# Layer 1 of a cross network: pairs packed in six full tiles and one of leftovers in three roles

**Profiler page.** One profiled execution on the slowest core, in us unless ns is written; L12 is line 12 of the kernel. 1 busy time (PEld: TensorE's weight loads), 2 busy tenths in 40 slices (PEclk: granted clock), 3 DMA queues, 4 the chain that ended last, 5 costly groups with the idle time before them and its releaser, 6 DMA issues.

```text
span 656.2 us, 11214 instructions
## 1 busy us (share of the span) xinstructions
PE 636.5 (97%) x2940; PEld 501.2 (76%) x2940; DVE 552.8 (84%) x1384; ACT 507.4 (77%) x1723; POOL 455.5 (69%) x416
## 2 busy tenths in 40 slices
PE   3989999999999999999999999999999999999998
PEld 1666757777778878788777888878777888888887
DVE  3798879799998988898899888979799898987880
ACT  1666758788888788788888878878887887878971
POOL 7775886979887786876878687777779774552320
PEclk9999999999999999999999999999999999999999
DMA  4654358231405050240504214050321405000000
GB/s 117 147 130 105 90 149 238 46 103 29 120 14 135 4 140 8 40 110 12 138 3 91 57 33 116 8 141 3 71 78 24 124 9 137 2 4 2 2 0 1
DMA packets 64909, 45.65 MB, mean 70 GB/s; under 512 B 36437, under 2 KB 47647, under 8 KB 64846
## 3 DMA queue, kind: packets, MB, share of 16 engines
q1 hardware_dynamic: 54335, 40.25, 23.1%
q0 software_dynamic: 5120, 1.32, 2.6%
q10 hardware_dynamic: 5391, 3.37, 1.8%
HBM read 38.47 MB, written 5.22 MB: 67 GB/s over the span
## 4 chain that ended last, share of the span: by engine, by line
PE 81%; DVE 9%; POOL 4%; issue 3%; ACT 2%; DMA 1%; DVEq 0%; POOLq 0%; ACTq 0%
PE ybank L555 18%; PE ybank L557 18%; PE ybank L556 18%; PE l1bank L514 7%; PE aux L603 5%; PE gbank L531 5%; DVE scaled L1040 4%; DVE added L1046 2%; PE l1bank L507 2%; PE l1bank L505 2%; PE l1bank L506 2%; ACT prod L790 1%; PE gbank L448 1%; POOL pairs L390 1%; POOL rows L379 1%
## 5 line engine op out<-in xcount | busy, mean ns | idle before, releaser
L790 ACT ACTIVATE prod<-ybank,x0pos 128x128 f32<-128x128 f32 x1536 | 416.9, 387 | 56.6 <-DVE added L1046 33.5
L555 PE MATMUL ybank<-w2h,x1h 128*128 128x512 f32 (+1 forms) x640 | 263.5, 412 | 3.9 <-DVE x1l L958 2.3
L557 PE MATMUL ybank<-w2h,x1l 128*128 128x512 f32 (+1 forms) x640 | 247.0, 386 | 0.0
L556 PE MATMUL ybank<-w2l,x1h 128*128 128x512 f32 (+1 forms) x640 | 246.7, 385 | 0.0
L1040 DVE SCALAR_TENSOR_TENSOR scaled<-ybank,x0pos,scaled 128x128 f32<-128x128 f32 x704 | 198.6, 341 | 49.5 <-PE ybank L557 49.3
L379 POOL DMA_INDIRECT rows<-in_table,ids x150 | 172.9, 1153 | 38.0 <-issue 33.4
L398 POOL TENSOR_TENSOR both<-scaled,added 128x512 f32<-128x512 f32 x63 | 81.7, 1297 | 124.3 <-DVE added L1046 124.2
L1046 DVE TENSOR_TENSOR added<-prod,added 128x512 f32<-128x512 f32 x192 | 155.5, 810 | 3.8 <-ACT prod L790 1.6
L555 PEld LDWEIGHTS ybank<-w2h,x1h 128*128 128x128 f32 x640 | 120.2, 188 | 37.2 <-DVE scaled L1040 8.1
L556 PEld LDWEIGHTS ybank<-w2l,x1h 128*128 128x128 f32 x640 | 120.3, 188 | 25.1
L557 PEld LDWEIGHTS ybank<-w2h,x1l 128*128 128x128 f32 x640 | 120.1, 188 | 23.4
(11 more groups left out here) (102 smaller groups left out, 389.2 us busy)
## 6 DMA issues: line engine op xcount, KB each, us to landing
pairs<-x0t SPq DMA_DIRECT2D x90, 234.0 KB
x0t<-x0per SPq DMA_DIRECT2D x45, 78.0 KB
factor<-x0t SPq DMA_DIRECT2D x45, 78.0 KB
gram<-in_f ACTq DMA_DIRECT2D x3, 832.0 KB, 6.1
rows<-in_table,ids POOLq DMA_INDIRECT x150
pairs<-x0t SPq DMA_DIRECT2D x15, 156.0 KB
x0diag<-x0pos SPq DMA_DIRECT2D x120, 10.0 KB
bounce<-rows SPq DMA_DIRECT2D x15, 80.0 KB, 1.6
```

What stands on the lines that cost most here:

```text
L555: nc.tensor.matmul(out, x1h[:, p, pos], high, start=True, stop=False)
L556: nc.tensor.matmul(out, x1h[:, p, pos], low, start=False, stop=False)
L557: nc.tensor.matmul(out, x1l[:, p, pos], high, start=False, stop=True).then_inc(y_ready, 1)
L790: done = nc.scalar.activation(prod[:, n % PRODS, j * M:(j + 1) * M], ybank[q % RING][:, j * M:(j + 1) * M], ACT.Copy, scale=x0pos[:, p, i, ...
```

**Old kernel.**

| | us |
|---|---|
| median of 3 runs (lowest, highest) | 657.74 (657.15, 658.97) |
| profiled execution, its own time | 657.96 |
| its span in the profile | 656.2 |
| TensorE matmul busy | 636.5 (97%) |
| VectorE busy | 552.8 (84%) |
| ScalarE busy | 507.4 (77%) |
| GpSimd busy | 455.5 (69%) |
| granted TensorE clock, mean | 1.00 |

**Task.**

```python
e = jnp.stack([tbl_0[ids[:, 0]], ..., tbl_38[ids[:, 38]]], axis=1)   # 512 x 39 x 16
x0 = xk = e
for W in (f0, f1, f2):
    g = xk.shape[1]                                  # 39, then 128, 128
    z = jnp.einsum('bfd,bgd->bfgd', x0, xk).reshape(b, f * g, d)
    cur = jnp.einsum('bpd,pm->bmd', z, W)            # f0: 1521 x 128
    outs.append(cur)
    xk = cur
z = jnp.sum(jnp.concatenate(outs, axis=1), axis=-1)
h = jnp.maximum(jnp.concatenate([z, dense_ctx], axis=1) @ W_top1 + b_top1, 0.0)
h = jnp.maximum(h @ W_top2 + b_top2, 0.0)
y = h @ W_top3
```

**Modification.** The 780 pairs are packed in another way: six tiles (four of 126 rows, two of 117) and 42 pairs left over. The leftovers stand in the seventh tile (REST, k = 6) three times, as rows 0 to 41, 42 to 83 and 84 to 125, with a factor of their own, `rest_factor`. In groups 0 to 3 its first 42 rows are one fp32 product, as before. From group 4 on, tiles 0, 2 and 4 are split into three products as before, and REST takes one fp32r product: a table `roles` makes its three copies high, high and low of the pairs, against high, low and high of the weights. The low parts now lie in the memory of `pairs` and `w1`, `split_h` has two buffers, and the fold on GpSimd works in place in `scaled` (its buffer `both` is gone), with VectorE waiting for the fold of two tiles before to have ended. Per group there are six small writes more into `x0t`, one load of the factor more, and one load of `rest_factor`. At the start TensorE makes one more selection (two for REST, one shifted copy less), ScalarE one more copy.

```diff
-NS = (F0 + 1) // 2
-SPT = 3
-NK = -(-NS // SPT)
-PAIR_ROWS = [F0 * len(range(k, NS, NK)) for k in range(NK)]
-FACTOR_START = [-NK * j % F0 for j in range(SPT)]
+SHIFTS = [9, 30, 19, 20, 1, 2]
+FACTOR_START = [9, 6, 3, 0]
+TAIL = 9
+ROWS = 3 * F0 + TAIL
+NK = len(SHIFTS) + 1
+REST = NK - 1
+REST_RUNS = [(9, 18, 21), (9, 28, 11), (29, 9, 10)]
+NR = sum(n for *_, n in REST_RUNS)
+ROLES = 3
+FP32_ROWS = [ROWS] * 4 + [ROWS - TAIL] * 2 + [NR]
+PAIR_ROWS = [ROWS] * 4 + [ROWS - TAIL] * 2 + [ROLES * NR]
...
-SPLIT_FROM, SPLIT = 4, [0, 2, 4, 6]
-HIGH_BEFORE, LOW_BEFORE = 0, 1
-W1_SPLIT_IN = 6
+SPLIT_FROM, FULL = 4, [0, 2, 4]
+SPLIT = FULL + [REST]
+HIGH_BEFORE, LOW_BEFORE = (0, 3), (1, 4)
+W1_SPLIT_IN, W1_LOW_IN = 6, GT * (SPLIT_FROM - 1) - 1
...
             def to_pairs(group, first, n):
...
+                for side in range(2):
+                    at = PER + side * NR
+                    for run in REST_RUNS:
+                        a, m = run[side], run[2]
+                        sp.dma_start(t["x0t"][p][at:at + m, cols],
+                                     x0per[a:a + m, p, some, :].rearrange("p b d -> p (b d)")).then_inc(x0t_in[p], 16)
+                        at += m
...
+                sp.dma_start(pairs[0:ROLES * NR, p, REST, cols], rest_of(p, 1, cols)).then_inc(shifted_in[p][REST], 16)
...
+            def load_rest_factor(group):
+
+                sp.wait_ge(*multiplied(group - 1, REST))
+                sp.dma_start(rest_factor[:], rest_of(group % 2, 0, slice(0, 512))).then_inc(rest_in, 16)
...
             def unit0():
...
-                for k in range(NK):
-                    nc.tensor.matmul(ybank[k // 2][0:SPT * F0, k % 2 * n:(k % 2 + 1) * n],
-                                     shift[:, k:k + SPT * F0], x0, start=True, stop=True).then_inc(shifted_full, 1)
+                for k, start in enumerate(SHIFTS):
+                    nc.tensor.matmul(ybank[k // 2][0:ROWS, k % 2 * n:(k % 2 + 1) * n],
+                                     shift[:, start:start + ROWS], x0, start=True, stop=True).then_inc(shifted_full, 1)
+                pe.wait_ge(pick_step, 2 * len(REST_RUNS))
+                nc.tensor.matmul(aux[0:NR, 0:n], pick[0], x0, start=True, stop=True).then_inc(shifted_full, 1)
...
             def layer1(group, ks):
...
                     if group >= SPLIT_FROM and k in SPLIT:
-                        i = SPLIT.index(k)
+                        n, i, split = PAIR_ROWS[k], SPLIT.index(k), split_index(group, k)
+                        pe.wait_ge(split_low, split + 1)
+                        if k == REST:
+                            pe.wait_ge(w1_rest_ready, 1)
+                            last = nc.tensor.matmul(l1bank[:], w1h[0:n, i, :], pairs_low[0:n, p, k, :],
+                                                    start=False, stop=True)
+                            continue
                         pe.wait_ge(w1l_ready, 1)
-                        pe.wait_ge(split_low, split_index(group, k) + 1)
-                        nc.tensor.matmul(l1bank[:], w1h[0:n, i, :], split_h[0:n, :], start=(k == 0), stop=False)
-                        nc.tensor.matmul(l1bank[:], w1l[0:n, i, :], split_h[0:n, :], start=False, stop=False)
-                        last = nc.tensor.matmul(l1bank[:], w1h[0:n, i, :], split_l[0:n, :],
-                                                start=False, stop=(k == NK - 1))
...
+                        nc.tensor.matmul(l1bank[:], w1h[0:n, i, :], split_h[0:n, split % 2, :], start=(k == 0), stop=False)
+                        nc.tensor.matmul(l1bank[:], w1l[0:n, k, :], split_h[0:n, split % 2, :], start=False, stop=False)
+                        nc.tensor.matmul(l1bank[:], w1h[0:n, i, :], pairs_low[0:n, p, k, :],
+                                         start=False, stop=False).then_inc(split_used, 1)
...
             def low(group, k):
...
+                if k == REST:
+
+                    if group == SPLIT_FROM:
+                        dve.wait_ge(roles_in, 16)
+                    nc.vector.scalar_tensor_tensor(out=pairs_low[0:n, group % 2, k, :], in0=h, scalar=roles[0:n, 0:1],
+                                                   in1=whole, op0=ALU.mult, op1=ALU.add).then_inc(split_low, 1)
...
             def tile(T):
...
-                dve.wait_ge(joined, T + 1)
+                if T > 1:
+
+                    dve.wait_ge(x2_ready, T - 1)
```

More of the change, by code:

```diff
@@ L90 @@
     PPAIRS_IN.update({T0 - 2: (group, [2]), T0 - 1: (group, [4]), T0: (group, [5, 6])})
-SPLIT_IN = {T: (group, k) for T, (group, ks) in LAYER1_IN.items() for k in ks if group >= SPLIT_FROM and k in SPLIT}
+SPLIT_IN = {T: [(group, k) for k in ks if k in SPLIT] for T, (group, ks) in LAYER1_IN.items() if group >= SPLIT_FROM}
 LAST_L1 = {T: group for T, (group, ks) in LAYER1_IN.items() if ks[-1] == NK - 1}
@@ L152, in build @@
         wt1d, denseT, y = beside[64:64 + D, 0:512], beside[64:64 + D, 512:512 + B], beside[96:97, 0:B]
-        factor = sb("factor", [SPT * F0, 2, 512])
-        pairs = sb("pairs", [SPT * F0, 2, NK, 512])
+        factor = sb("factor", [ROWS, 2, 512])
+        rest_factor = sb("rest_factor", [ROLES * NR, 512])
+        with nc.sbuf_tensor("pairs", [ROWS, 2, NK, 512], fp32) as pairs:
+            pass
+        pairs_low = sb("pairs_low", [ROWS, 2, NK, 512], fp32r)
         x0pos = sb("x0pos", [128, 2, GT, FP])
@@ L158, in build @@
         x1l = sb("x1l", [M, 2, 512], fp32r)
-        w1 = sb("w1", [SPT * F0, NK, M])
+        with nc.sbuf_tensor("w1", [ROWS, NK, M], fp32) as w1:
+            pass
+        w1l = sb("w1l", [ROWS, NK, M], fp32r)
         w2h = sb("w2h", [M, F0, M], fp32r)
@@ L182, in build @@
         at_start = h1[:].rearrange("p k b -> p (k b)")
-        shift, shift_factor = at_start[:, 0:PER], at_start[:, PER:PER + SPT * F0]
+        shift, shift_factor = at_start[:, 0:PER], at_start[:, PER:PER + ROWS]
+        pick = [at_start[:, PER + ROWS + NR * side:PER + ROWS + NR * (side + 1)] for side in range(2)]
         unit_rows = h2[:].rearrange("p k b -> p (k b)")[:, 0:UNIT_GATHERS * D].rearrange("p (k d) -> p k d", d=D)
[L185 to L188, removed]
+        split_h = sb("split_h", [ROWS, 2, 512], fp32r)
+        w1h = sb("w1h", [ROWS, len(SPLIT), M], fp32r)
+        roles = sb("roles", [ROLES * NR, 2])
         ident = sb("ident", [128, 128])
@@ L293, in spread_unit @@
                     to_pairs(0, first, n)
+                    cols = slice(first * D, (first + n) * D)
+                    sp.dma_start(rest_factor[:, cols], rest_of(0, 0, cols)).then_inc(rest_in, 16)
             def to_pairs(group, first, n):
@@ L299, in to_pairs, with rest_of @@
                 for start in range(0, PER, F0):
[L300 to L303, removed]
+                    sp.dma_start(t["x0t"][p][start:start + F0, cols],
+                                 x0per[0:F0, p, some, :].rearrange("p b d -> p (b d)")).then_inc(x0t_in[p], 16)
+                for side in range(2):
[5 more added lines that the diff above has]
+                        at += m
+                sp.wait_ge(x0t_in[p], from_unit1(group, 16 * X0T_WRITES))
                 for j, start in enumerate(FACTOR_START):
-                    sp.dma_start(factor[j * F0:(j + 1) * F0, p, cols], t["x0t"][p][start:start + F0, cols]
+                    m = min(F0, ROWS - j * F0)
+                    sp.dma_start(factor[j * F0:j * F0 + m, p, cols], t["x0t"][p][start:start + m, cols]
                                  ).then_inc(factor_in[p], 16)
-                for k in range(NK):
-                    sp.dma_start(pairs[0:PAIR_ROWS[k], p, k, cols], t["x0t"][p][k:k + PAIR_ROWS[k], cols]
+                for k, start in enumerate(SHIFTS):
+                    sp.dma_start(pairs[0:PAIR_ROWS[k], p, k, cols], t["x0t"][p][start:start + PAIR_ROWS[k], cols]
                                  ).then_inc(shifted_in[p][k], 16)
+                sp.dma_start(pairs[0:ROLES * NR, p, REST, cols], rest_of(p, 1, cols)).then_inc(shifted_in[p][REST], 16)
+            def rest_of(p, side, cols):
+                at = PER + side * NR
+                return t["x0t"][p][at:at + NR, cols].unsqueeze(0).broadcast_to([ROLES, NR, cols.stop - cols.start])
+            def load_rest_factor(group):
+                sp.wait_ge(*multiplied(group - 1, REST))
+                sp.dma_start(rest_factor[:], rest_of(group % 2, 0, slice(0, 512))).then_inc(rest_in, 16)
             def spread(group):
@@ L356, in _ @@
                 diagonal(group)
+                if group + 1 < NGROUPS:
+                    load_rest_factor(group + 1)
                 if group + 2 < NGROUPS:
@@ L385, in multiply_pairs @@
                 p = group % 2
-                pool.wait_ge(factor_in[p], from_unit1(group, 16 * SPT))
+                pool.wait_ge(factor_in[p], from_unit1(group, 16 * len(FACTOR_START)))
                 for k in ks:
@@ L389, in multiply_pairs @@
                     pool.wait_ge(shifted_in[p][k], from_unit1(group, 16))
```

(89 more changed lines are left out.)

71 lines of the change are left out of this document (43 added, 28 removed).

**After the run.** Change in run time: +2.8%.

| | before | after |
|---|---|---|
| median, us | 658.26 (4 runs) | 676.47 (4 runs; 675.33 to 676.88) |
| ratio to before, 95% interval | | 1.0275 (1.0255 to 1.0296) |
| profiled execution, its own time | 657.96 | 676.88 |
| its span | 656.2 | 675.1 |

What follows compares the result with a forecast made beforehand. The prediction took TensorE to bound the kernel nearly everywhere from about 24 us. Its terms, -5.5 + 1.4 + 0.5 = -3.6 us, gave 654.1 us; it predicted 654.0 us, range 651.8 to 656.6.

Steps and rivals of the forecast that it cites:

- TensorE sets the pace, and two products of 0.23 us less in 12 groups are 5.5 us: From about 24 us, TensorE bounds nearly everywhere; one split tile's three products become one in groups 4 to 15: -5.5 us.
- About three of the twelve savings are lost where VectorE sets the pace, leaving 4.1 us: Stretches without layer-3 and MLP products, one every 16 tiles, each hold one of four shortened slots: 1.4 us lost.
- one stretch that the forecast had named: Where a chunk's slots hold no layer-3 or MLP products: TensorE has least to do, VectorE sets the pace.
- VectorE keeps as many passes: ScalarE, VectorE and GpSimd keep as many passes over 512 columns as before; no time was added for this.
- The start costs 0.5 us: one more selection, one more copy: Before the first products: nine TensorE selections for eight, 0.45 us; the leftovers' copy on ScalarE perhaps 0.1 us.
- The fold in place on GpSimd, and the later release of its buffer, have slack: In each tile GpSimd's fold ends some 3 us after its start, with most of a tile left; no cost.
- The additional DMA has slack: The additional DMA was said to have slack and got no term in the sum.
- The strongest way to the other side: pairs that land too late, 0.5 us in each group, 661 us: Serial embedding queue delays pairs, TensorE stands perhaps 0.5 us in each of 14 groups: 661 us; slower given 0.07.

**Why the prediction was wrong.**

The forecast was 654.0 us (651.8 to 656.6); measured were 676.5 us.

**The main cause.** Two loads that the change adds per group read the 42 leftover rows of DRAM three times in one transfer, with the three roles as outermost dimension. Such a transfer moves 68 to 71 GB/s with the 16 DMA engines 0.18 to 0.25 busy, where the pairs' loads of the kernel before move 253 GB/s at a share of 0.80 (131 to 134 us). Loads and writes issued behind it in the same queue wait for it: an 80 KB write on which the next group hangs took 8.6 us and not 1.6 us. With the same bytes as one transfer per role, nothing else altered, the kernel took 667.8 us for 676.5 us, and 659.25 us for 669.7 us where the 1 KB table of the second cause was loaded early. So the form alone costs 8.7 to 10.5 us of the 18.2 us. That the slow transfer is carried by three engines is read from the share (3/16 = 0.19) and from the packets: three of them were under way at nearly every moment, and of the 128 packets of the 80 KB write just 24 (3/16) had to wait, for some 6 us. The Trainium skill, page "DMA: Bandwidth & Descriptors", section "Rules for kernel authors", says so of "a leading zero-stride broadcast of c copies": it stays on at most c engines. The trace agrees, with c = 3 and a share of 0.18 and 0.19.

**The second cause, nearly as large.** The 1 KB table that tells the roles apart is loaded behind the embeddings of group 3 in a queue that works in order, and VectorE asks for it in tile 6. VectorE stood 19.8 us for it, and TensorE 13.9 us behind VectorE. With the table loaded at the start the kernel took 669.7 us; with its use moved to tile 10 and the load left in place 670.4 us (one run); with both causes removed 659.25 us against 659.23 us for the kernel before (ratio 0.9995, 0.9985 to 1.0006). The old kernel, given that load and that wait and nothing else, took 664.6 us in its one run, 6.3 us more, of which 4.8 us arose in the tile that waits.

Now the steps of the forecast:

- *TensorE sets the pace, and two products of 0.23 us less in 12 groups are 5.5 us.* Right in price: the slot after, with one fp32 and one fp32r product, costs 1.09 us, and the folds (GpSimd's last step in each tile, the landmark here) gain some 0.48 us in each group where TensorE sets the pace. That it sets the pace nearly everywhere does not hold for the beginning after the change: TensorE was busy 88.2 of the first 121.7 us, where the kernel before had 84.8 of 101.1 us up to the same fold.
- *About three of the twelve savings are lost where VectorE sets the pace, leaving 4.1 us.* Held in size: between tiles 17 and 62, which hold eleven of the twelve, the kernel after gains 4.3 us on the one before, and three of the eleven, at tiles 30, 42 and 46, bring only 0.06 to 0.12 us. In one stretch that the forecast had named VectorE was busy 9.5 and 9.8 us of 10; it is now busy 9.97 and 9.79 (347 to 367 us), and this is where tile 30 gains its 0.06 us.

```profile
347.00:357.00 10.00, 9.83 (x44) 7.79 (x43) 9.97 (x26) 8.57 (x29) 7.28 (x7) 1.00 0.27 78
357.00:367.00 10.00, 9.85 (x42) 7.48 (x41) 9.79 (x25) 9.09 (x32) 7.64 (x7) 1.00 0.02 2
```

- *VectorE keeps as many passes.* True in count, not in time: the operation that forms the leftovers' part takes 1.24 to 1.27 us in each of its 12 uses, 15.0 us in all. The subtraction it replaces took 0.68 us in eight of its 12 uses and 1.24 to 1.26 us in the other four, 10.4 us in all. So this operation gives VectorE 4.6 us more to do; what that costs the kernel was not measured.
- *The start costs 0.5 us: one more selection, one more copy.* The traces bear this out as far as they can tell. In the changed kernel with only 42 rows of leftovers, not three copies, loaded in groups 0 to 3 and the table early (657.75 us), the folds of tiles 0 to 2 come 0.5 us later than before. The old kernel with the late table added, which is the kernel before in this stretch, has 0.33 us there in its trace, so differences of this size also come between two executions. What the forecast left out comes later: the same kernel with 42 rows lags 0.5 us at tile 9 and 3.0 us at tile 14. Of the 2.6 us between them, 1.2 us are a wait of VectorE in tile 14 for the pairs of the next group, the same queue again (from group 4 on this kernel has the three-role loads); the other 1.4 us (tiles 10 and 11) were not traced to a cause.

```profile
DVE pairs L1063 <- DMA pairs<-x0t: 1.2, 1, 1.2
```

- *The fold in place on GpSimd, and the later release of its buffer, have slack.* Held: no wait of VectorE after the change is put down to GpSimd.
- *The additional DMA has slack.* This is the step that failed. It was judged by what the engines do: GpSimd and VectorE had slack in steady state. The queue that loads was costed only as a risk, at 0.5 us per group, and its new loads not at all. What slack it has in the first 120 us does not lie where the table needs it: in before it stood free from 72.2 to 81.3 us, ahead of the rows of group 3. After, these rows came into it at 88.2 us, their steps took until 107.0 us with the three-role loads among them, and VectorE needed a value behind them at 96.1 us. The forecast did not mention the new table at all, though the change loads it behind the third group and uses it in tile 6.
- *The strongest way to the other side: pairs that land too late, 0.5 us in each group, 661 us.* The right mechanism, a serial queue, with the wrong place and size: nothing is lost after tile 14, and 23.2 us before it, 15.0 us of them in one tile.

Why 4.3 us of real gain end in no gain even when both causes are removed: the lag of the first 17 tiles takes it back. In the kernel with 42 rows, 3.0 us of lag at tile 17 less 3.7 us won up to tile 62 leave -0.7 us, and the ratio of the timed runs is 0.9995. In the kernel with a transfer per role it is 6.8 us less 4.2 us, in the slowest of its ten runs (660.6 us); its median is 659.25 us. Why its lag is already 5.2 us at tile 2 in this trace, where the same kernel with the late table has 0.9 us, is open.

**What to carry to other kernels.**

Cost an added load by three things: its bytes, its outermost dimension, and who stands behind it in its queue. A broadcast over a few copies was cheaper here as one transfer per copy; other forms were not tried. Even a small constant goes ahead of the first bulk transfer of its queue, or its first use goes behind the moment when the queue has surely reached it; to find that moment, read the issue times of the queue in the trace of before and set them beside the tile in which the new wait stands.

**What the runs showed of the hardware that was not expected.**

- A transfer's form slows other transfers: while one with an outermost dimension of 3 was under way, an 80 KB write behind it took 8.6 us at a DMA share of 0.18 to 0.28. Of its 128 packets 104 had started within 1 us of its issue, and the last 24 waited some 6 us more. Idle DMA engines did not help it.
- A 1 KB load took 8.9 us from issue to the instruction that waited for it, right behind 1.7 MB of pairs, with the DMA share at 0.88 (103 to 117.3 us).
- In a gap of 13.9 us without a matmul the granted clock fell (mean 0.63 from 103 to 117.3 us). It was 0.51 in the 3 us behind the gap, close to the lower of the two levels (1.2 GHz), and 1.00 again from 121 us on (after; columns as above):

```profile
103.00:117.30 14.30, 0.41 (x2) 0.00 (x0) 1.40 (x6) 0.00 (x0) 1.22 (x2) 0.63 0.88 244
117.30:120.30 3.00, 2.96 (x8) 2.57 (x9) 2.96 (x8) 2.38 (x9) 0.00 (x0) 0.51 0.99 276
121.00:124.00 3.00, 2.65 (x13) 1.88 (x11) 2.96 (x9) 3.00 (x14) 2.14 (x3) 1.00 0.77 264
```

- `scalar_tensor_tensor` over 126x512 from SBUF into fp32r took 1.24 to 1.27 us in its 12 uses; `tensor_tensor` of the same shape took 0.68 to 0.86 us in its 24 uses.
